# GroupNorm attention on eight cores: score products regrouped by rows, two blocks at a time, three score banks

## The chip, the cores and the metric

The kernel runs on all eight cores of one Trainium2 chip, one image on each core; the cores share no work. The metric is the time of the slowest core in microseconds of device time, the median of several executions.

## The reference, cut to what matters

```python
# x: (8, 384, 32, 32) f32, a core takes one image: C = 384 channels, N = 1024 tokens
def gn(v, G=32, eps=1e-05):              # GroupNorm without weights
    ...
tokens = gn(x).reshape(B, C, N).transpose(0, 2, 1)
qkv = (tokens @ w_qkv.T).reshape(B, N, 3, 8, 48).transpose(2, 0, 3, 1, 4)
q, k, v = qkv[0], qkv[1], qkv[2]         # 8 heads of 48
attn = softmax(einsum('bhnd,bhmd->bhnm', q, k) * 48 ** -0.5)
out = einsum('bhnm,bhmd->bhnd', attn, v).transpose(0, 2, 1, 3).reshape(B, N, C)
return x + (out @ w_proj.T + b_proj).transpose(0, 2, 1).reshape(B, C, H, W)
```

## The kernel before, in words

To come near float32 with float16 products, a factor is kept as a high and a low float16 part. A projection is a sum of three products: high times high, high times low, low times high. The scores have all four.

**Score blocks.** The unit of the main loop is a score block `g` of 128 keys by 512 queries: 8 heads x 2 halves of the queries x 8 tiles of keys = 128 blocks (`STEPS`). A block is made by two products into one bank of PSUM (`scores`, L470 to L485): L484 over 97 rows (the head's 48 rows of high keys twice, against high queries and low queries, and a row with the shift), L485 over 96 rows (low keys twice). `assemble_q` and `assemble_k` (L306 to L315) bring the rows of a head together with DMAs from SP: `qx` holds 48 rows of high queries, 48 of low ones and the shift row; `kx` holds the keys twice, in both parts. A head that lies in one tile of 128 channels needs four copies, heads 2 and 5 lie in two tiles and need eight. ScalarE turns a block into exponentials in float32 (`exp`, L613), whose upper halves are read as bfloat16 (`p_hi`); the rest (`p_low` on VectorE, L785, or the same on GpSimd, L975) is the low part. `DVE_PAIRS` says which pairs of blocks VectorE takes: up to block 96 the pairs 0, 8, 16, ..., later every fourth block and then more often. `values` (L487 to L502) multiplies both parts with the values, eight short products a block, six blocks (`LAG`) behind the scores.

**Maxima.** The shift of a query is its largest score. One head ahead of the scores (`FIRST` = 14 slots), `max_chunk` (L453 to L468) makes, per 128 queries, two products with the high parts of the keys: q times the difference of the keys' halves (`k_diff`, L762), and q times the second half. ScalarE takes the Relu of the first (`relu`, L635) and VectorE adds the second and takes the maximum over the row (`block_max`, L771). For head 0 the operands lie in 48 rows of `qk`, high parts alone; for the others the products go over 96 rows of `qx` and `kx`, both parts of q. After four of these VectorE scales the four columns (`half_maxima`, L779), TensorE turns them (`max_turn`, L442; the first half by L440), VectorE copies the row (L751, the first by L749), and SP sends it into `qx` (`row`, L320). The first block of each half waits for that row.

**Further work of TensorE** is placed by hand in slots, the list `AUX` (L67 to L73): the rest of the q/k units (nine products of 512 columns each), V units (nine of 192 columns), the turns of the maxima and of the output. Their results leave through two PSUM banks in turn (`aux_ps`), emptied by ScalarE (`aux_high`, L605, L607) and VectorE (`aux_out`, L740, L743, L751). Slot `s` of the loop at L553 issues the scores of block `s - 14`, one maximum's product, the units of the slot, and the values of block `s - 20`. ScalarE (L652), VectorE (L892) and GpSimd (L971) walk the same slots, each queue strictly in order.

**Banks of PSUM**: two for scores, two for values, two for maxima, two for the other units; eight in all. A block's first product waits for the exponential two blocks before.

**Output of a half** (8 blocks): ScalarE copies the part of low products (`out_vlow`), VectorE adds and takes the reciprocal (`normalise`), GpSimd divides (`divide`, L962), ScalarE rounds (`out_high`) and GpSimd subtracts for the low part (`out_low`, L969). At the end `first_shares` and `last_shares` project, and SP stores.

**Head of the kernel.** GpSimd writes constants, among them the shift unit into one row of `kx` of every head (L947); VectorE makes the GroupNorm statistics and the normalised input (`h_norm`, L719), and TensorE computes the first four q/k units (`first_qk_units`), once L543 has seen four constants.

Of the kernel before, what the change touches and what calls it, by code (L numbers as in the profile page):

```python
# [6 lines left out]
def groupnorm_attention_kernel(nc: bass.Bass, x, w_qkv_t, w_proj_t, bias, out):  # L7
# [16 lines left out]
    P, CT, N = x.shape  # L24
# [21 lines left out]
    XR = 2 * D  # L46
# [13 lines left out]
    BEFORE = -2  # L60
# [10 lines left out]
    TURN_SLOT = [FIRST + HS * heads + LAG + DRAIN + 2 for heads in (-(-(t + 1) * P // D) for t in range(CT - 1))]  # L71
    AUX += [(TURN_SLOT[t] + 2 * part, "turn", 2 * t + part) for t in range(CT - 1) for part in range(2)]
    AUX.sort()  # L73
    V_LOW_SLOT = 1
    PROJ_SLOTS = (31, 36, 44)
# [4 lines left out]
    AUX_IN_SLOT = {}  # L80
    for slot, kind, i in AUX:
        AUX_IN_SLOT.setdefault(slot, []).append((kind, i))

    OTHER_BANKS = [AUX_NUMBER["qk", NH + half] for half in range(NH)]

    def free_before(n):

        after_others = OTHER_BANKS[-1] < n <= OTHER_BANKS[-1] + RING
        return 0 if n < RING or n in OTHER_BANKS else n - RING + 1 - (len(OTHER_BANKS) if after_others else 0)

    def emptied_in(slot, kind):

        return slot + (1 if kind == "max_turn" else 2)

    AUX_EMPTIED = {}
    for slot, kind, i in AUX:
        if slot != BEFORE:
            AUX_EMPTIED.setdefault(emptied_in(slot, kind), []).append((kind, i))
    assert all(later[0] >= emptied_in(*use[:2]) for use, later in zip(AUX, AUX[RING:]) if use[0] != BEFORE)
    order = [(emptied_in(slot, kind), kind != "max_turn") for slot, kind, _ in AUX if slot != BEFORE]  # L100
    assert order == sorted(order)
# [14 lines left out]
    def half_done(g, delay):  # L116

        g -= LAG + NT - 1 + delay
        return g // NT if g >= 0 and g % NT == 0 and g < STEPS else None
# [10 lines left out]
    HEAD_DMAS = [2 * len(head_pieces(u, 0)) + 2 * len(head_pieces(u, CT)) for u in range(HEADS)]  # L130

    ctx = ExitStack()
    with ctx:
# [217 lines left out]
        def _(pe):  # L351
# [118 lines left out]
            def scores(g):  # L470
# [10 lines left out]
                if g >= RING:  # L481
                    pe.wait_ge(p_ready, g - RING + 1)
# [530 lines left out]
```

## Time and profile before

| | us |
|---|---|
| median of 3 runs (205.90 to 206.04) | 205.93 |
| the profiled execution | 207.84 |
| span of its slowest core (core 6) | 206.4 |
| spans of the other cores | 203.5 to 204.3 |
| PE busy on core 6 | 185.7 (90%) |
| DVE busy | 141.7 (69%) |
| ACT busy | 134.6 (65%) |
| POOL busy | 131.1 (64%) |

PE is TensorE, PEld its weight loads, DVE VectorE, ACT ScalarE, POOL GpSimd, SP the queue that issues DMAs. A span runs from the first to the last instruction of a core. TensorE's matmuls overlap, so a row's duration is longer than the distance to the next start.

### The profile page before, as it was taken

How to read it: one execution, taken by the hardware profiler on the slowest of the kernel's cores; microseconds unless marked ns; L12 is line 12 of the kernel's file. 1: busy time of each engine (PE TensorE's matmuls, PEld its weight loads, DVE VectorE, ACT ScalarE, POOL GpSimd, SP SyncE). 2: the span in 40 equal slices, each digit the busy share in tenths (PEclk: the TensorE clock that was granted, in tenths of full speed). 3: DMA queues.
4: the chain of work that ended last, by engine and by line, in shares of the span. 5: the costliest groups of instructions: out<-in, count | busy, mean ns of one | idle time of the engine just before them, and what ended most of it. 6: DMA issues, size and time to landing. Idle time of an engine off the chain costs nothing.

```text
span 206.4 us, 4914 instructions; the slowest of 8 cores (203.5 to 206.4 us)
## 1 busy us (share of the span) xinstructions
PE 185.7 (90%) x1832; PEld 109.5 (53%) x1832; DVE 141.7 (69%) x338; ACT 134.6 (65%) x274; POOL 131.1 (64%) x137
## 2 busy tenths in 40 slices
PE   0069978999999999999999999999999899999990
PEld 0056434553567565656566666655556446566550
DVE  3569988548458656678657497677767678979362
ACT  2059483257578868686767878787978786766210
POOL 8900050005729678689777999989999985894100
PEclk9999999599999999999999999999999999999999
DMA  6991016100114240000014404000000000000044
GB/s 129 268 320 46 2 38 154 40 0 0 43 24 109 61 97 20 3 3 0 5 38 79 115 5 112 0 3 3 3 0 3 0 3 0 3 2 3 0 152 154
DMA packets 6303, 10.55 MB, mean 51 GB/s; under 512 B 1160, under 2 KB 2312, under 8 KB 6280
## 3 DMA queue, kind: packets, MB, share of 16 engines
q1 hardware_dynamic: 6280, 10.24, 18.7%
q8 instruction: 14, 0.23, 0.5%
q14 instruction: 9, 0.07, 0.1%
HBM read 3.93 MB, written 1.57 MB: 27 GB/s over the span
## 4 chain that ended last, share of the span: by engine, by line
PE 80%; DMA 6%; DVE 5%; ACT 3%; SPq 2%; POOL 1%; issue 1%; DVEq 0%; ACTq 0%; POOLq 0%
PE sm_ps L467 13%; PE score_ps L484 13%; PE score_ps L485 13%; PE o_ps L498 11%; PE aux_ps L365 8%; PE aux_ps L354 7%; PE o_ps L500 5%; DMA p_f<-w_qkv_t 5%; DMA qx<-max_t 2%; PE o_ps L402 1%; PE score_ps L528 1%; PE aux_ps L528 1%; PE o_ps L528 1%; PE score_ps L365 1%; SPq L324 1%; ACT qk L605 1%
## 5 line engine op out<-in xcount | busy, mean ns | idle before, releaser
L975 POOL TENSOR_TENSOR p_lo<-p_f 128x512 f16<-128x512 f32 x86 | 99.7, 1182 | 30.3 <-ACT p_f L613 29.9
L613 ACT ACTIVATE p_f<-score_ps 128x512 f32<-128x512 f32 x128 | 76.6, 605 | 30.1 <-PE score_ps L485 28.5
L771 DVE CUSTOM_DVE_ANT_0 pair_max<-sm_ps,excess 128x512 bf16<-128x512 f32 x64 | 44.1, 689 | 42.6 <-ACT excess L635 33.7
L498 PE MATMUL o_ps<-v_sb,p_f 128*128 128x97 f16 x512 | 52.4, 205 | 0.0
L500 PE MATMUL o_ps<-v_sb,p_lo 128*128 128x49 f16 x512 | 49.5, 184 | 0.0
L484 PE MATMUL score_ps<-qx,kx 97*128 97x512 f16 x128 | 48.3, 377 | 1.2 <-DMA qx<-max_t 0.7
L485 PE MATMUL score_ps<-qx,kx 96*128 96x512 f16 x128 | 48.5, 379 | 0.0
L498 PEld LDWEIGHTS o_ps<-v_sb,p_f 128*128 128x128 bf16 x512 | 41.7, 97 | 12.0 <-DVE p_lo L785 0.2
L500 PEld LDWEIGHTS o_ps<-v_sb,p_lo 128*128 128x128 f16 x512 | 38.9, 96 | 11.3
L635 ACT ACTIVATE excess<-sm_ps 128x512 f32<-128x512 f32 x64 | 38.3, 598 | 9.4 <-PE sm_ps L467 9.4
L785 DVE TENSOR_TENSOR p_lo<-p_f 128x512 f16<-128x512 f32 x42 | 39.5, 952 | 1.2 <-ACT p_f L613 1.2
L467 PE MATMUL sm_ps<-kx,qx 96*128 96x512 f16 x56 | 21.2, 378 | 0.0
L467 PE MATMUL sm_ps<-k_diff,qx 96*128 96x512 f16 x56 | 21.1, 378 | 0.0
L969 POOL TENSOR_TENSOR o_lo<-o_n,o_hi 128x192 f16<-128x192 f32 x15 | 10.4, 693 | 8.4 <-ACT o_hi L625 8.4
L484 PEld LDWEIGHTS score_ps<-qx,kx 97*128 97x128 f16 x128 | 12.3, 96 | 2.4 <-DMA qx<-max_t 0.9
L955 POOL TENSOR_SCALAR x_res<-x_res,bias_sb 128x1024 f32<-128x1024 f32 x3 | 3.3, 1121 | 15.3 <-DVE wqkv_lo L715 15.3
L962 POOL TENSOR_TENSOR o_n<-o_sum,o_den 128x192 f32<-128x192 f32 x15 | 9.5, 635 | 5.4 <-DVE o_den L793 5.4
L354 PE MATMUL aux_ps<-wqkv_hi,h_hi 128*128 128x192 f16 x48 | 12.4, 259 | 0.3 <-DVE qk L740 0.3
L485 PEld LDWEIGHTS score_ps<-qx,kx 96*128 96x128 f16 x128 | 12.3, 96 | 0.5
L354 PE MATMUL aux_ps<-wqkv_hi,h_lo 128*128 128x192 f16 x48 | 12.5, 260 | 0.0
L354 PE MATMUL aux_ps<-wqkv_lo,h_hi 128*128 128x192 f16 x48 | 12.4, 258 | 0.0
L365 PE MATMUL aux_ps<-h_hi,wqkv_hi 128*128 128x512 f16 x30 | 10.9, 392 | 0.0
(138 smaller groups left out, 242.2 us busy)
## 6 DMA issues: line engine op xcount, KB each, us to landing
kx<-qk SPq DMA_DIRECT2D x12, 192.0 KB, 3.3
p_f<-w_qkv_t SPq DMA_DIRECT2D x3, 576.0 KB, 9.4
x_res<-x SPq DMA_DIRECT2D x6, 256.0 KB, 6.0
out<-x_res SPq DMA_DIRECT2D x6, 256.0 KB, 2.4
qx<-qk SPq DMA_DIRECT2D x12, 96.0 KB, 2.3
wp_st<-w_proj_t SPq DMA_DIRECT2D x1, 576.0 KB, 11.2
kx<-qk SPq DMA_DIRECT2D x4, 128.0 KB, 2.5
qx<-qk SPq DMA_DIRECT2D x4, 64.0 KB, 2.0
```

The costliest lines, as they stand in the source:

```text
L354: mm = nc.tensor.matmul(ps_ap, lhs, rhs, start=(n == 0), stop=(n == len(terms) - 1))
L365: mm = nc.tensor.matmul(bank[:], (wqkv_hi, wqkv_lo)[w][:, t, o], (h_hi, h_lo)[h][:, t, c], start=(first and n == 0), stop=(last and n == l ...
L467: nc.tensor.matmul(sm_ps[second][:], q[:, nt * P:(nt + 1) * P], k[:, tokens(1)] if second else k_diff[0:rows, u % 2, :], start=True, stop= ...
L484: nc.tensor.matmul(score_ps[g % RING][:], kx[u][0:XR + 1, 0, m], qx[u][0:XR + 1, c], start=True, stop=False)
L485: nc.tensor.matmul(score_ps[g % RING][:], kx[u][0:XR, 1, m], qx[u][0:XR, c], start=False, stop=True).then_inc(score_full, 1)
L498: nc.tensor.matmul(bank[:, q * VW:q * VW + 2 * D + 1], p_hi[:, r, c], v_sb[:, mt, u, 0:2 * D + 1], start=(mt == 0 and q == 0), stop=False, ...
L500: mm = nc.tensor.matmul(bank[:, q * VW + D:q * VW + 2 * D + 1], p_lo[:, r, c], v_sb[:, mt, u, D:2 * D + 1], start=False, stop=(mt == NT - ...
L613: nc.scalar.activation(p_f[:, g % PRING, :], score_ps[g % RING][:], ACT.Exp, scale=SCALE).then_inc(p_ready, 1)
L635: nc.scalar.activation(excess[:, k % 2, :], sm_ps[0][:], ACT.Relu).then_inc(excess_ready, 1)
L771: nc.vector.tensor_tensor_reduce(pair_max[:, k % 2, :], sm_ps[1][:], excess[:, k % 2, :], 1.0, LEAST, ALU.add, ALU.max, max_row[:, n % 2, ...
L785: nc.vector.tensor_tensor(p_lo[:, r, :], p_f[:, r, :], p_hi[:, r, :], ALU.subtract).then_inc(plo_dve, 1)
L975: nc.gpsimd.tensor_tensor(p_lo[:, r, :], p_f[:, r, :], p_hi[:, r, :], ALU.subtract).then_inc(plo_pool, 1)
```

## The change

The low and high parts are laid out anew. The opening product of a block goes over 112 rows: high keys and queries in rows 0 to 47, the shift row at 48 and rows of zeros up to 63, low keys against high queries in rows 64 to 111 (head 0: 113 rows, with the shift row at 96). The closing product takes high keys and low queries in rows 0 to 47 alone; the product of the low parts is no longer formed. A maximum's product takes high parts of both in rows 64 to 111 (`qx`, and a new tensor `qk2`), for head 0 still rows 0 to 47. The loops of TensorE, ScalarE and VectorE go over periods of two slots. There are three score banks and one bank for the other units, which before the first score share the third score bank. ScalarE does a period's Relu ahead of its exponentials. The slots of the units move, two more V units stand ahead of the first score, and `out_low` moves from GpSimd to VectorE. GpSimd writes 17 constants in place of 8.

```diff
-    XR = 2 * D
+    SCORES = 3
+    UP = 64
+    KD = UP + D
+    SHIFT_ROW = [UP + 32] + [D] * (HEADS - 1)
+    FIRST_SHIFT = SHIFT_ROW[0]
...
-    AUX += [(NT * (n + 1) + (n > 0), "max_turn", n) for n in range(HALVES)]
-    AUX += [(s, "v", i) for i, s in enumerate((3, 5, 9, 11, 13, 14, 20, 23, 27, 30, 38, 46, 54, 62, 70, 84))]
-    AUX += [(s, "qk", QK_BEFORE + i) for i, s in enumerate((-1, 1, 18, 21, 34, 42, 50, 58))]
+    AUX += [(NT * (n + 1), "max_turn", n) for n in range(HALVES)]
+    AUX += [(s, "v", i) for i, s in enumerate((2, 4, 6, 7, 10, 11, 12, 14, 26, 30, 38, 46, 54, 62, 66, 70))]
+    AUX += [(s, "qk", QK_BEFORE + i) for i, s in enumerate((-2, 0, 18, 22, 34, 42, 50, 58))]
...
-        kx = [sb(f"kx{u}", [P, 2, N], F16) for u in range(HEADS)]
+        kx = [sb(f"kx{u}", [P, N], F16) for u in range(HEADS)]
+        qk2 = [sb(f"qk2_{u}", [P, N], F16) for u in range(HEADS)]
...
-        score_ps = [ps(f"score_ps{i}") for i in range(RING)]
+        score_ps = [ps(f"score_ps{i}") for i in range(SCORES)]
-        aux_ps = [ps(f"aux_ps{i}") for i in range(RING)]
+        aux_ps = ps("aux_ps")
...
-        CONSTS = 4 + HEADS
+        CONSTS = 4 + 1 + 2 * HEADS
...
-            return qx[u][0:XR, :], kx[u][0:XR, 0, :]
+            return qx[u][UP:KD, :], qk2[u][UP:KD, :]
...
             def assemble_q(u):
+                sp.wait_ge(const_done, rows_ready(u))
                 for tile, p0, n, r in head_pieces(u, 0):
-                    for part, to in ((0, r), (1, D + r)):
-                        sp.dma_start(qx[u][to:to + n, :], qk[p0:p0 + n, part, tile, :]).then_inc(asm_done[u], 16)
+                    sp.dma_start(qx[u][r:r + n, :], qk[p0:p0 + n, 0, tile, :]).then_inc(asm_done[u], 16)
+                    sp.dma_start(qk2[u][r:r + n, :], qk[p0:p0 + n, 1, tile, :]).then_inc(asm_done[u], 16)
+                for tile, p0, n, r in upper_pieces(u, 0):
+                    sp.dma_start(qx[u][r:r + n, :], qk[p0:p0 + n, 0, tile, :]).then_inc(asm_done[u], 16)
             def assemble_k(u):
                 for tile, p0, n, r in head_pieces(u, CT):
-                    for to in (r, D + r):
-                        sp.dma_start(kx[u][to:to + n, :, :], qk[p0:p0 + n, :, tile, :]).then_inc(asm_done[u], 16)
+                    sp.dma_start(qk2[u][UP + r:UP + r + n, :], qk[p0:p0 + n, 0, tile, :]).then_inc(asm_done[u], 16)
+                    sp.dma_start(kx[u][r:r + n, :], qk[p0:p0 + n, 0, tile, :]).then_inc(asm_done[u], 16)
+                for tile, p0, n, r in upper_pieces(u, CT):
+                    sp.dma_start(kx[u][r:r + n, :], qk[p0:p0 + n, 1, tile, :]).then_inc(asm_done[u], 16)
...
-            def scores(g):
+            def open_scores(g):
...
+                if g >= SCORES:
+                    pe.wait_ge(p_ready, g - SCORES + 1)
+                rows = KD + 1 if SHIFT_ROW[u] > UP else KD
+                nc.tensor.matmul(score_ps[g % SCORES][:], kx[u][0:rows, mt * P:mt * P + P], qx[u][0:rows, tokens(half)], start=True, stop=False)
+
+            def close_scores(g):
+                nc.tensor.matmul(score_ps[g % SCORES][:], kx[u][0:D, mt * P:mt * P + P], qk2[u][0:D, tokens(half)], start=False, stop=True)\
+                    .then_inc(score_full, 1)
...
-            for s in range(min(AUX_IN_SLOT.keys() - {BEFORE}), FIRST + STEPS):
+            for s in range(FIRST_PERIOD, FIRST + STEPS, 2):
                 g = s - FIRST
                 if g >= 0:
-                    scores(g)
-                if 0 <= s < STEPS:
-                    max_chunk(s)
-                for kind, i in AUX_IN_SLOT.get(s, []):
-                    aux(kind, i)
+                    open_scores(g)
+                    open_scores(g + 1)
+                for half in range(2):
+                    if g >= 0:
+                        close_scores(g + half)
+                    if 0 <= s < STEPS:
+                        max_chunk(s + half)
+                for kind, i in AUX_IN_PERIOD.get(s, []):
+                    if kind != "max_turn" or i == 0:
+                        aux(kind, i)
                 if g >= LAG:
-                    values(g - LAG)
...
+                    for f in (g - LAG, g + 1 - LAG):
+                        values(f)
+                        if f in SHARE_AFTER:
+                            first_shares(*SHARE_AFTER[f])
+                for kind, i in AUX_IN_PERIOD.get(s, []):
+                    if kind == "max_turn" and i > 0:
+                        aux(kind, i)
...
@@ ScalarE's loop
+                if 0 <= s < STEPS:
+                    relu(s // 2)
                 if 0 <= g < STEPS:
                     exp(g)
-                if s < STEPS and s % 2 == 0:
-                    relu(s // 2)
+                    exp(g + 1)
...
-                half = half_done(g, 1)
+                half = half_done(g, 0)
                 if half is not None:
                     out_vlow(half)
...
@@ VectorE's loop
-                for kind, i in AUX_EMPTIED.get(s, []):
+                for kind, i in AUX_IN_PERIOD.get(s - 2, []):
                     if kind == "max_turn":
                         aux_out(kind, i)
...
+                if 0 <= s < STEPS:
                     block_max(s // 2)
-                    if s % NT == NT - 1:
+                    if s % NT == NT - 2:
                         half_maxima(s // NT)
...
+                for f in (g - 2, g - 1):
+                    if 0 <= f < STEPS and low_by_dve(f):
+                        p_low(f)
+                for kind, i in AUX_IN_PERIOD.get(s, []):
+                    if kind != "max_turn":
+                        aux_out(kind, i)
...
+                half = half_done(g, 3)
+                if half is not None:
+                    if half == HALVES - 1:
+                        last_copy(0)
+                    out_low(half)
...
@@ GpSimd
+            nc.gpsimd.memset(kx[0][FIRST_SHIFT:FIRST_SHIFT + 1, :], SHIFT_UNIT).then_inc(const_done, 1)
             for u in range(HEADS):
-                nc.gpsimd.memset(kx[u][XR:XR + 1, 0, :], SHIFT_UNIT).then_inc(const_done, 1)
+                nc.gpsimd.memset(kx[u][32:UP, :], SHIFT_UNIT).then_inc(const_done, 1)
+                nc.gpsimd.memset(qx[u][32:UP, :], 0.0).then_inc(const_done, 1)
...
-            def out_low(n):
-                u, half = divmod(n, NH)
-                pool.wait_ge(ohi_ready, n + 1)
-                nc.gpsimd.tensor_tensor(o_lo[:, q, c], o_n[:, n % 2], o_hi[:, q, c], ALU.subtract).then_inc(olo_ready, 1)
```

## Rows read from the trace of the kernel before

**Rows 1.** Cores: span and mean granted TensorE clock.

```profile
core 0: 203.9 us, clock 1.000
...
core 6: 206.4 us, clock 0.982
```

**Rows 2.** Timeline, core 0, PE, blocks 86 and 87: start us, us, engine, line.

```profile
152.18 0.38 PE L484 MATMUL score_ps<-qx,kx 97*128 97x512 f16 x1
...
152.61 0.38 PE L467 MATMUL sm_ps<-kx,qx 96*128 96x512 f16 x1
...
153.11 0.38 PE L484 MATMUL score_ps<-qx,kx 97*128 97x512 f16 x1
```

**Rows 3.** Timeline, core 0, PE: first products of blocks 0, 48, 96, 112.

```profile
42.49 0.38 PE L484 MATMUL score_ps<-qx,kx 97*128 97x512 f16 x1
...
105.03 0.38 PE L484 MATMUL score_ps<-qx,kx 97*128 97x512 f16 x1
...
154.96 0.38 PE L484 MATMUL score_ps<-qx,kx 97*128 97x512 f16 x1
...
172.76 0.38 PE L484 MATMUL score_ps<-qx,kx 97*128 97x512 f16 x1
```

**Rows 4.** Groups by line, core 0: xcount | busy us, mean ns | idle before.

```profile
L975 POOL TENSOR_TENSOR p_lo<-p_f 128x512 f16<-128x512 f32 x86 | 99.7, 1181 | 28.0 <-ACT p_f L613 27.6
...
L771 DVE CUSTOM_DVE_ANT_0 pair_max<-sm_ps,excess 128x512 bf16<-128x512 f32 x64 | 44.1, 688 | 40.9 <-ACT excess L635 32.0 <-issue 7.8 <-PE sm_ps L467 1.0
...
L785 DVE TENSOR_TENSOR p_lo<-p_f 128x512 f16<-128x512 f32 x42 | 39.5, 951 | 1.2 <-ACT p_f L613 1.2
```

**Rows 5.** Timeline, core 0, PE: 48 rows between 96 and 97.

```profile
44.31 0.38 PE L485 MATMUL score_ps<-qx,kx 96*128 96x512 f16 x1
...
44.63 0.39 PE L467 MATMUL sm_ps<-qk 48*128 48x512 f16 x1
...
44.95 0.39 PE L484 MATMUL score_ps<-qx,kx 97*128 97x512 f16 x1
```

**Rows 6.** Timeline, core 0, ScalarE, and the product that waited for it.

```profile
44.73 0.60 ACT L613 ACTIVATE p_f<-score_ps 128x512 f32<-128x512 f32 x1 [0.31 <-PE score_ps L485]
...
142.22 0.59 ACT L613 ACTIVATE p_f<-score_ps 128x512 f32<-128x512 f32 x1
...
142.88 0.38 PE L484 MATMUL score_ps<-qx,kx 97*128 97x512 f16 x1
...
150.64 0.59 ACT L635 ACTIVATE excess<-sm_ps 128x512 f32<-128x512 f32 x1
151.11 0.60 ACT L613 ACTIVATE p_f<-score_ps 128x512 f32<-128x512 f32 x1
```

**Rows 7.** Timeline, core 0: a row's copy and the product behind it.

```profile
145.42 0.20 DVE L751 COPY max_t<-aux_ps 4x128 f16<-4x128 f16 x1
...
147.28 0.39 PE L484 MATMUL score_ps<-qx,kx 97*128 97x512 f16 x1 [0.33 <-DMA qx<-max_t]
```

**Rows 8.** Timeline, core 0, DMA issues of SP: the keys of head 2.

```profile
57.77 2.59 SPq L315 DMA_DIRECT2D kx<-qk  x4
```

**Rows 9.** Timeline, core 0, head of the kernel.

```profile
2.94 7.20 POOL L947 MEMSET kx<- 1x1024 f16 x8
...
11.24 0.56 PE L418 MATMUL aux_ps<-mean_var,group_mean 128*128 128x1 f32 x2 [11.24 <-DVE mean_var L842]
...
15.05 2.45 DVE L719 TENSOR_SCALAR h_f<-x_res,gn 128x512 f32<-128x512 f32 x4
```

**Rows 10.** Timeline, core 0, VectorE: key differences and low parts.

```profile
41.55 0.41 DVE L762 TENSOR_TENSOR k_diff<-kx 96x512 f16<-96x512 f16 x1
...
120.61 0.96 DVE L762 TENSOR_TENSOR k_diff<-kx 96x512 f16<-96x512 f16 x1
...
126.01 1.48 DVE L785 TENSOR_TENSOR p_lo<-p_f 128x512 f16<-128x512 f32 x1
...
141.87 0.68 DVE L785 TENSOR_TENSOR p_lo<-p_f 128x512 f16<-128x512 f32 x1
```

More of the change, by code:

```diff
@@ L73, in groupnorm_attention_kernel @@
+    AUX += [(s, "v", i) for i, s in enumerate((2, 4, 6, 7, 10, 11, 12, 14, 26, 30, 38, 46, 54, 62, 66, 70))]
+    AUX += [(s, "qk", QK_BEFORE + i) for i, s in enumerate((-2, 0, 18, 22, 34, 42, 50, 58))]
+    TURN_PERIOD = [(FIRST + HS * heads + LAG + DRAIN + 1) // 2 for heads in (-(-(t + 1) * P // D) for t in range(CT - 1))]
+    AUX += [(2 * TURN_PERIOD[t] + 4 * part, "turn", 2 * t + part) for t in range(CT - 1) for part in range(2)]
     AUX.sort()
-    V_LOW_SLOT = 1
-    PROJ_SLOTS = (31, 36, 44)
+    V_LOW_SLOT = 0
@@ L78, in groupnorm_attention_kernel @@
+    FIRST_PERIOD = -2
+    PROJ_SLOTS = (30, 36, 44)
     SHARE_AFTER = {STEPS - 15: (0, 0), STEPS - 5: (0, 1), STEPS - 3: (1, 0)}
     AUX_NUMBER = {(kind, i): n for n, (_, kind, i) in enumerate(AUX)}
-    AUX_IN_SLOT = {}
-    for slot, kind, i in AUX:
[L82 to L101, printed above, removed]
+    LAST_OTHER = max(n for n, (slot, kind, i) in enumerate(AUX) if slot < FIRST - 2)
@@ new lines, in groupnorm_attention_kernel, with free_before @@
+    BANK_OF = []
+    for n, (_, kind, i) in enumerate(AUX):
+        if (kind, i) in (("qk", NH), ("qk", NH + 1)):
+            BANK_OF.append(("score", i - NH))
+        elif (kind, i) in (("gn", 1), ("qk", 1)) or QK_BEFORE + 2 <= n <= LAST_OTHER and n % 2 == 1:
+            BANK_OF.append(("score", SCORES - 1))
+        else:
+            BANK_OF.append(("aux", 0))
+    def free_before(n):
+        return max((m + 1 for m in range(n) if BANK_OF[m] == BANK_OF[n]), default=0)
+    AUX_IN_PERIOD = {}
@@ L128, in head_pieces, with upper_pieces @@
         return got
-    HEAD_DMAS = [2 * len(head_pieces(u, 0)) + 2 * len(head_pieces(u, CT)) for u in range(HEADS)]
+    def upper_pieces(u, first_tile):
+        got = []
+        for tile, p0, n, r in head_pieces(u, first_tile):
+            cut = min(max(SHIFT_ROW[u] - UP - r, 0), n) if SHIFT_ROW[u] > UP else n
+            got += [(tile, p0, cut, UP + r)] + ([(tile, p0 + cut, n - cut, UP + r + cut + 1)] if cut < n else [])
+        return got
+    HEAD_DMAS = [sum(2 * len(head_pieces(u, tile)) + len(upper_pieces(u, tile)) for tile in (0, CT)) for u in range(HEADS)]
     ctx = ExitStack()
@@ L439, in aux @@
                         for q in range(QT):
[L440 removed]
+                            mm = nc.tensor.matmul(bank[0:FIRST_SHIFT + 1, q * P:(q + 1) * P], first_neg[:, q, :], ident[:], start=True, stop=True)
                     else:
@@ L645, in _ @@
             w_square(V)
-            for kind, i in AUX_IN_SLOT[BEFORE]:
+            for kind, i in AUX_IN_PERIOD[BEFORE]:
                 if (kind, i) in HIGHS:
@@ L975, in _ @@
                     nc.gpsimd.tensor_tensor(p_lo[:, r, :], p_f[:, r, :], p_hi[:, r, :], ALU.subtract).then_inc(plo_pool, 1)
-                half = half_done(g, 2)
-                if half is not None:
+                half = half_done(g - 1, 1)
+                if half is not None and half < HALVES - 1:
                     divide(half)
-                half = half_done(g, 4)
-                if half is not None:
-                    out_low(half)
 def build_program(nc, x_shape, wqkv_shape, wproj_shape, bias_shape):
```

91 lines of the change are left out of this document (40 added, 51 removed).

## The prediction

> **What bounds the kernel now.** I read the cores first, then TensorE's order of time, because matmuls are pipelined and their starts tell more than their busy time. Core 6 alone shows a reduced granted clock (0.982), and it ends 2.5 us after core 0, which had the full clock [rows 1]. The profiled execution took 207.84 us for core 6's span of 206.4, so 1.4 us lie around the span; the other seven spans (203.5 to 204.3) with that 1.4 end at 205.7 at most, close to the median shown, 205.93. So I work on core 0's trace and add the sum to 205.93. In a step of one score block, without other work, two wide products start 0.43 us apart (0.216 each), and the next step starts 0.93 after this one: three wide products, 0.65, and eight short ones for the values, 0.28 [rows 2]. Nothing idles in that, so TensorE is the bound. From the first score block (42.49) to the 49th the stage takes 62.5 us, from there to the 97th 49.9, from there to the 113th 17.8, and 31 remain [rows 3]. A second engine is near: in the first 96 blocks GpSimd makes six of every eight low parts at 1.18 us, 7.1 us, beside a TensorE time of some 7.6 for eight blocks that hold no projection [rows 4].
>
> **The new period on TensorE.** Two blocks take two opening products over all rows (0.43), twice a closing product beside a maximum's product, and two blocks' values (0.56). The trace has products over 48 rows (head 0's maxima) between wider ones: there the next start comes 0.32 us later, when the height falls and when it rises, instead of 0.216 [rows 5]. Each period pays that 0.10 twice. No row shows two products in different rows of the array at once. The lag in a pair lies between nothing and a whole start, 0.216; I take 0.05, near the lower end, since the two share neither rows nor bank. It shows once per period, as the first pair's lag runs beside the second's closing product. Period: 0.43 + 0.10 + 0.43 + 0.05 + 0.10 + 0.56 = 1.67, against 1.86 now.
> The Trainium skill, TensorE: Matmul & The Clock Gate, section Part 3: Packing small matmuls, has matmuls in different row groups run concurrently, their starts about 4 ns apart; by it the period would be 1.63. No run here shows it yet.
>
> **The loop through ScalarE.** With three banks the second opening product of a period waits for the first exponential of the period before, and ScalarE now does that period's Relu ahead of it, which waits for the maximum's product. From that product's start: 0.42 to ScalarE's start (44.31 to 44.73), 0.47 from a Relu to the exponential behind it, 0.60 for the exponential, 0.07 until TensorE starts, 0.31 to the closing product, 0.05 to the next maximum's product: 1.92 us [rows 5, 6]. So a period behind a short one costs 1.92, not 1.67, and more than today's 1.86. A V unit (nine products of 192 columns, 0.75 at 0.216 per 512) or a q/k unit (nine of 512, 1.94) in the period before hides the loop.
>
> **The row chain.** The first product of each half of a head waits for a row of shifts. Its copy (L751) now stands on VectorE behind a block maximum and both low parts of the pair 8k. From block 8k's start: 1.67 for the period, 0.53 + 0.24 + 0.05 to the next maximum's product (with the loop's wait), 0.42, 0.60, 0.03 and 0.77 to the end of the block maximum, 1.90 for two low parts: 6.2 us [rows 4]. From the copy to the first product are 1.86 in the trace, where that product did wait for the row [rows 7]. So eight blocks take at least 8.1; blocks 64 to 95 now take some 8.05 per eight (a share of the 49.9 in rows 3).
>
> **Sum, stage by stage.** Blocks 0 to 47: the first eight take 2.24 + 1.31 + 3.65 + 1.67 = 8.9 (a V unit in the first period, a q/k unit in the third, no values before the seventh block, and head 0's maxima share no period). Each further eight holds both units: 4 x 1.67 + 0.2 for a row's transpose + 0.75 + 1.94 + 0.3 of loop = 9.9. That is 58.4, and 0.3 for a row behind SP: heads 2 and 5 go from eight copies to twelve, the others from four to six (head 0 to eight), at 0.65 an issue, and one row is queued behind head 2's keys, which issue 1.3 longer [rows 8]. Against 62.5: **-3.8**. Elsewhere SP idles between rows, so its further issues cost nothing; that cover is gone only where keys and a row come together.
> Blocks 48 to 95: 8.7 (two V units), 8.6, and 4 x 8.1 = 49.7 against 49.9: **-0.2**. Blocks 96 to 111: VectorE has four low parts (3.8) and four maxima (3.1) in eight blocks, and with the rest, now with the subtraction taken from GpSimd, 8.3 to 8.9, about as long as now: **0**. From block 114 seven periods have no maxima to share with but pay both changes of height, 7 x 0.2: **+1.4**. Ahead of the first score two more V units (1.5) stand among the maxima, less some changes of height and a stall that they fill: **+1.0**.
> GpSimd's constants: 17 memsets in place of 8, 0.9 each, so they end at 18.2, not 10.1. TensorE's first wait now asks for the ninth, at 11.0, just ahead of its first product at 11.2: nothing, and 0.2 of cover [rows 9]. But VectorE normalises from 15.05, and the projections wait for that. Nothing shows such an operation beside a memset. One row against another, a key difference took 0.41 with GpSimd idle and 0.96 beside it; a low part 0.68 at best and 0.95 in the mean [rows 4, 10]. Ends: 0, and one memset ahead of each piece, which brings the third tile's cast 2.8 later and the products 1.8, after the 1.0 they can absorb. I take the nearer row, the low parts: five operations x 0.27 = 1.4, half absorbed: **+0.7**.
> Total -3.8 - 0.2 + 1.4 + 1.0 + 0.7 = -0.9: **205.0 us**.
> The Trainium skill, SBUF — State Buffer, section Who interferes with whom, has VectorE's tensor_scalar in its two-port mode and a GpSimd operation block each other for a whole instruction. By that rule the memset term is 1.8 and the sum 206.1; the key difference at 0.96 agrees with it for an operation that reads, and no row has a memset in that place.
>
> **Rivals.**
> *VectorE comes late (slower).* The second maximum's product, now in the middle of TensorE's period, waits for the block maximum before it, and both this and the row's copy stand behind a pair of low parts. For it: a low part can take 1.48 [rows 10], and VectorE gets GpSimd's subtraction. Against: the early eights are 9.9 long and forgive it. Price: a pair of 1.48 and 0.95 is 0.5 over the mean, in each of the eight eights from block 48, 4 us: 209.0. It decides where the row's copy starts over 6.2 after its eight's first block.
> *VectorE and GpSimd are relieved (faster).* GpSimd loses 15 subtractions, low parts collide less, and the row chain falls below the loop. Eights without units then take 4 x 1.92 = 7.7: 8.7 + 8.4 + 30.8 for blocks 48 to 95 (-2.0), 16.6 for 96 to 111 (-1.2). With the other terms: 202.0.
> *The memsets block fully.* The head costs 1.8 instead of 0.7: 206.1, and up to 207 if TensorE's clock falls in the wait.
> *The pairs do not overlap (the change does not do what it says).* Each of 55 periods is 2 x 0.216 - 0.05 longer, 2.05, and TensorE stays the bound: 55 x 0.19 = 10.5, and 1.4 + 1.0 + 0.7: about 219. Against it: the operands lie in disjoint rows, and each closing product has its maximum's product right behind it.
>
> **From cases to numbers.** A measurement of this kernel tells about 0.2% (0.4 us) from no change. The forecast case has 0.45 (203.5 to 206.3: 0.29 faster, 0.09 same, 0.07 slower), VectorE late 0.19, relieved 0.19, memsets full 0.11 (0.03 same, 0.08 slower), no overlap 0.06. So faster 0.48, same 0.12, slower 0.40. Both signs hold much; the likeliest case's own range is 203.5 to 206.3. The range takes in all but the case without overlap and the outer tails: 201.3 to 209.3.
>
> **What would show it.** Closing and maximum's products under 0.06 apart at the start; 0.31 from an opening to a closing start; periods of 1.9 in which TensorE waits for p_f ahead of the second opening; eights of 9.9, later of 8.1 with a wait for max_t's row; 0.81 per block after the last maximum; the first projection not over 0.7 later. I am wrong if eights without units fall to 7.0 (no loop), if starts in a pair stay 0.216 apart, or if the projections start over 2 us later.

## The result, and the profile after

The changed kernel takes **268.86 us** (median of 4 runs, 268.46 to 269.3) against 205.92 of the kernel before in the same comparison: ratio 1.3057, 95% interval 1.3034 to 1.308. The forecast was 205.0 with a range of 201.3 to 209.3, so it missed by 64 us and on the wrong side. The profiled execution took 268.98 us; its spans are 262.3 to 267.3.

The cores after (to be read beside [rows 1]):

```profile
core 0: 266.7 us, clock 0.865
...
core 3: 267.3 us, clock 0.879
```

The clock's records begin only at 24.2 us on core 0 (at 19.9 before); until then the profile prints 1.00, so these means tell nothing of the head of the kernel.

What TensorE waited for, after, core 3 (us in total, times, longest):

```profile
PE aux_ps L393 <- DVE max_t L797: 15.8, 5, 3.4
PE sm_ps L495 <- DVE max_row L818: 11.6, 8, 2.1
PE aux_ps L446 <- DVE mean_var L887: 11.5, 1, 11.5
PE aux_ps L382 <- DVE max_t L797: 5.7, 2, 3.4
PE aux_ps L478 <- DVE max_t L797: 3.4, 1, 3.4
```

The third row is the start, as before. The first, fourth and fifth are one wait, 24.9 us in eight places: a q/k unit (L393), a V unit (L382) or a turn of the output (L478) needs the one spare bank, in which the turned maxima still stand until VectorE copies them out (L797). The second is another: a maximum's second product waits for the block maximum before it (L818). No wait for a DMA is in the list. One of the eight places, from the timeline of VectorE, TensorE and GpSimd on core 3 (start us, us, engine, line):

```profile
93.90 0.69 DVE L818 CUSTOM_DVE_ANT_0 pair_max<-sm_ps,excess 128x512 bf16<-128x512 f32 x1 [0.78 <-ACT excess L680]
...
94.52 2.95 DVE L832 TENSOR_TENSOR p_lo<-p_f 128x512 f16<-128x512 f32 x2
97.39 1.19 DVE L856 TENSOR_TENSOR o_lo<-o_n,o_hi 128x192 f16<-128x192 f32 x1
98.50 0.20 DVE L797 COPY max_t<-aux_ps 4x128 f16<-4x128 f16 x1
```

```profile
94.00 0.22 PE L470 MATMUL aux_ps<-ident,max_neg 128*4 128x128 f16 x1
...
94.73 0.39 PE L519 MATMUL score_ps<-qk,kx 48*128 48x512 f16 x1
94.74 0.39 PE L495 MATMUL sm_ps<-k_diff,qx 48*128 48x512 f16 x1
94.96 0.38 PE L519 MATMUL score_ps<-qk,kx 48*128 48x512 f16 x1
94.97 0.38 PE L495 MATMUL sm_ps<-qk,qx 48*128 48x512 f16 x1
98.76 0.61 PE L393 MATMUL aux_ps<-h_hi,wqkv_hi 128*128 128x512 f16 x1 [3.42 <-DVE max_t L797]
```

```profile
94.44 5.04 POOL L1018 TENSOR_TENSOR p_lo<-p_f 128x512 f16<-128x512 f32 x4 [1.78 <-ACT p_f L658]
```

The maxima are turned at 94.00. VectorE first makes both low parts of the pair, in 2.95 us beside GpSimd's own (a single one can take 0.68, [rows 10]), then o_lo, 1.19; it empties the bank at 98.50, and TensorE stands still for 3.42 us. In its next stretch, from 98.6, it runs at half its clock. The same stretch in windows (columns: us, then busy us of PE, PEld, DVE, ACT, POOL, granted clock, DMA share, GB/s):

```profile
88.40:95.20 6.80, 6.68 (x81) 3.46 (x80) 4.48 (x12) 5.71 (x14) 3.27 (x4) 1.00 0.09 25
95.20:98.60 3.40, 0.14 (x2) 0.00 (x0) 3.40 (x4) 1.57 (x3) 3.40 (x4) 0.85 0.00 0
98.60:102.10 3.50, 3.34 (x8) 1.16 (x9) 0.71 (x3) 0.00 (x0) 0.88 (x1) 0.50 0.00 0
102.10:105.50 3.40, 3.40 (x37) 1.83 (x36) 0.75 (x1) 1.52 (x4) 0.00 (x0) 0.66 0.00 0
```

The q/k unit's products start 0.43 us apart there (0.216 in [rows 2]). So this wait is paid once, and then up to once more.

Where VectorE's time went, after, core 3 (xcount | busy, mean ns), to be read beside [rows 4]:

```profile
L832 DVE TENSOR_TENSOR p_lo<-p_f 128x512 f16<-128x512 f32 x42 | 51.4, 1264 | 1.2 <-ACT p_f L658 1.2
...
L856 DVE TENSOR_TENSOR o_lo<-o_n,o_hi 128x192 f16<-128x192 f32 x16 | 14.8, 927 | 5.9 <-ACT o_hi L670 5.9
```

A low part costs 1264 ns there, not 951, and the subtraction taken from GpSimd 927.

The sum of it, against core 3's span: 24.9 + 11.6 = 36.5 us of waits, at most half of the 65 us at 1.2 GHz (32) and about 3 at the start make 72 at most; 63 were measured. The clock is the loose term. Half of such a stretch is lost only where TensorE would have run without a stop, and some of it lies inside the waits: from 95.20 to 98.60 TensorE stands still while the clock is already down to 0.85 in the mean. To what each part comes is what the runs had to tell.

### The profile page after: what moved, and what is told of

Read it like the earlier page. It is cut to its first block and busy times, and to the rows that moved or that the text cites. A ratio compares the mean times of both kernels' runs of the same rounds, so it can differ in the third digit from the quotient of the medians.

```text
span 267.3 us, 4952 instructions; the slowest of 8 cores (262.3 to 267.3 us)
## 1 busy us (share of the span) xinstructions
PE 207.9 (78%) x1832; PEld 103.1 (39%) x1832; DVE 173.3 (65%) x353; ACT 136.3 (51%) x274; POOL 130.0 (49%) x131
## 5 line engine op out<-in xcount | busy, mean ns | idle before, releaser
L658 ACT ACTIVATE p_f<-score_ps 128x512 f32<-128x512 f32 x128 | 69.3, 599 | 9.5 <-PE score_ps L519 9.5
L818 DVE CUSTOM_DVE_ANT_0 pair_max<-sm_ps,excess 128x512 bf16<-128x512 f32 x64 | 43.9, 685 | 38.4 <-ACT excess L680 34.5
L832 DVE TENSOR_TENSOR p_lo<-p_f 128x512 f16<-128x512 f32 x42 | 51.4, 1264 | 1.2 <-ACT p_f L658 1.2
L513 PE MATMUL score_ps<-qx,kx 112*128 112x512 f16 (+1 forms) x128 | 47.5, 435 | 2.1 <-ACT p_f L658 0.4
L519 PE MATMUL score_ps<-qk,kx 48*128 48x512 f16 x128 | 43.0, 418 | 0.0
L495 PE MATMUL sm_ps<-qk,qx 48*128 48x512 f16 x56 | 23.4, 418 | 10.9 <-DVE max_row L818 10.9
L393 PE MATMUL aux_ps<-h_hi,wqkv_hi 128*128 128x512 f16 x24 | 12.8, 535 | 17.9 <-DVE max_t L797 15.8
L495 PE MATMUL sm_ps<-k_diff,qx 48*128 48x512 f16 x56 | 23.8, 426 | 0.0
L856 DVE TENSOR_TENSOR o_lo<-o_n,o_hi 128x192 f16<-128x192 f32 x16 | 14.8, 927 | 5.9 <-ACT o_hi L670 5.9
L519 PEld LDWEIGHTS score_ps<-qk,kx 48*128 48x128 f16 x128 | 7.3, 96 | 27.9 <-issue 27.8
L513 PEld LDWEIGHTS score_ps<-qx,kx 112*128 112x128 f16 (+1 forms) x128 | 10.9, 105 | 10.7 <-ACT p_f L658 8.4
L382 PE MATMUL aux_ps<-wqkv_hi,h_hi 128*128 128x192 f16 x39 | 10.3, 264 | 6.0 <-DVE max_t L797 5.7
L393 PE MATMUL aux_ps<-h_lo,wqkv_hi 128*128 128x512 f16 x24 | 12.4, 516 | 0.0
```

Of the source, the lines that this page charges most:

```text
L393: mm = nc.tensor.matmul(bank[:], (wqkv_hi, wqkv_lo)[w][:, t, o], (h_hi, h_lo)[h][:, t, c], start=(first and n == 0), stop=(last and n == l ...
L495: nc.tensor.matmul(sm_ps[second][:], q[:, nt * P:(nt + 1) * P], k[:, tokens(1)] if second else diff, start=True, stop=True).then_inc(sm_fu ...
L513: nc.tensor.matmul(score_ps[g % SCORES][:], kx[u][0:rows, mt * P:mt * P + P], qx[u][0:rows, tokens(half)], start=True, stop=False)
L519: nc.tensor.matmul(score_ps[g % SCORES][:], kx[u][0:D, mt * P:mt * P + P], qk2[u][0:D, tokens(half)], start=False, stop=True)\
L658: nc.scalar.activation(p_f[:, g % PRING, :], score_ps[g % SCORES][:], ACT.Exp, scale=SCALE).then_inc(p_ready, 1)
L818: nc.vector.tensor_tensor_reduce(pair_max[:, k % 2, :], sm_ps[1][:], excess[:, k % 2, :], 1.0, LEAST, ALU.add, ALU.max, max_row[:, n % 2, ...
```

## The experiments

Two theories stood first. **A**: TensorE waits because VectorE comes late (bank and block maximum), and its clock falls behind each wait. **B**: products over few rows, or two at a time, bring the clock down themselves. Ratios are to the kernel before, in the same comparison. An eight is one half of a head, 8 blocks or 4 periods. Every kernel below computes all of the reference except c1_narrow.

**a1_units, a2_copy, a4_spread: three ways to the late copy.**

```
a1: AUX "v"  ... 26 -> 28, 66 -> 68;  "qk" 18, 34, 42, 50, 58 -> 20, 36, 44, 52, 60;
    "turn": 2 * TURN_PERIOD[t] + 4 * part -> + 2 + 2 * part
a2: in VectorE's period: block_max, half_maxima, then aux_out("max_turn") of this
    period, then p_low;  the copy at the start of the next period goes
a4: low_by_dve(g):  g % 4 == 0 below block 96  (was the pair 8k, 8k + 1)
```

> From the changed kernel; only the places in the order of the work move: the units (projections of q, k and v) that stood in the period right behind a maximum's transposition, and the turns, come one period later. It computes all of the reference. Theory A (TensorE waits because the one spare bank is emptied late by VectorE, and its clock falls after each such wait): the waits at L393 and L382 for the copy L797, 21 us in all, nearly go, and with them about half of the 63 us at half clock: 268.9 - 21 - 15 = about 233, range 225 to 245. Rival B (the products in the two halves of the rows themselves bring the clock down): the waits go, the clock stays near 0.87: 248 or more. Rival C (VectorE has too much to do, wherever the units stand): the waits move to L495 and L519 and the time stays over 260.

Measured: 258.39 us, ratio 1.2538 (1.2515 to 1.256), clock 0.887 to 0.906. It fits none of the three in number; by kind it is rival C. The waits for the bank are gone, and this stands in their place (core 0):

```profile
PE sm_ps L495 <- DVE max_row L818: 26.3, 15, 2.1
```

VectorE is as late as it was, and the next product that needs it waits, 15 times up to 2.1 us.

> From the changed kernel; one edit on VectorE: the copy of the turned maxima stands right behind the block maximum of the same period, ahead of that period's low parts. Theory A: the same waits go as in the run with moved units, so 225 to 245, and the row's copy starts some 3 us earlier; where TensorE's transposition, which stands last in its period, is now late for VectorE, VectorE waits up to 1 us and block maxima come later, which would show as L495 waits and a time near 250. Rival B: 248 or more with the clock near 0.87. Rival C: over 260.

Measured: 234.05 us, ratio 1.1353 (1.1281 to 1.1426), clock 0.920 to 0.941. As theory A has it: one line moved gives back 35 of the 63 us. What is left (core 0):

```profile
PE sm_ps L495 <- DVE max_row L818: 16.8, 14, 2.0
```

> From the changed kernel; VectorE takes one single block in four (blocks 0, 4, 8, ...) below block 96 in place of one pair in eight, so it never has two low parts back to back there, and just as many in all. Theory A: each copy and each block maximum comes 1.26 us earlier in the bad periods; the waits of 2.0 to 3.4 us shrink to 0.7 to 2.1: 268.9 - 8 x 1.26 - 8 x 1.26 and about 10 of clock = about 239, range 232 to 252. Rival C (VectorE's load, not its order): no change within 3 us. Rival D (the low parts cost 1.26 because they run beside GpSimd's): they get shorter than 1.1 when alone, and L832 falls below 47 us in sum.

Measured: 242.58 us, ratio 1.1778 (1.1757 to 1.1798). As theory A has it. Rival D fell: single low parts still took 1196 ns each, 49.5 us in sum, as GpSimd makes its own beside them (86 of them, 1188 ns each).

**a5_lower: no pair can overlap, on the changed kernel.**

```
max_operands(u):  return qx[u][0:D, :], kx[u][0:D, :]      # was [UP:KD] of qx and qk2
k_diff rows 0:D for every head
```

> From the changed kernel; the maxima's products take their operands from the lower rows (the true halves of q and k there), so no two products can run beside each other. Same result, same instructions, same places. Theory A (the waits set the time, not the products): each period's two pairs cost 0.22 more each, 0.45 per period in the periods without a wait, less in the others: 268.9 + 10 = about 279, range 270 to 290. Rival B (the packed products bring the clock down): the clock returns to over 0.95 and the time falls by 20 or more, below 250. Where the time stays within 2 us, the pairs bring nothing here.

Measured: 306.57 us, ratio 1.4886 (1.4861 to 1.491), clock 0.754 to 0.785. Rival B has the wrong sign, and theory A's 279 is 28 short. The windows of core 0 show where it goes:

```profile
184.00:226.00 42.00, 42.00 (x246) 17.18 (x245) 18.68 (x44) 17.41 (x36) 19.02 (x19) 0.50 0.00 1
226.00:269.00 43.00, 43.00 (x260) 18.55 (x258) 21.53 (x47) 18.44 (x38) 17.86 (x17) 0.50 0.01 1
270.00:290.00 20.00, 20.00 (x218) 10.44 (x216) 11.16 (x24) 9.10 (x21) 5.96 (x6) 1.00 0.01 2
```

The clock falls behind a wait of 1.5 us and then stays at half for 85 us in which TensorE never stands still (42.00 of 42.00 busy). It is full again behind the last maximum's product (265.1).

**c1_narrow: is it the 48 rows?** Asked of the kernel before.

```
max_operands(u):  return qx[u][0:D, :], kx[u][0:D, 0, :]   # was 0:XR, 96 rows
rows = D in max_chunk, k_diff and key_differences of every head
```

It leaves the low half of q out of the maxima.

> From the kernel before the change: the maxima's products and the key differences of heads 1 to 7 take 48 rows in place of 96 (the low half of q is left out of the maxima). No other instruction changes. Theory N (a stream of products over few rows brings TensorE's clock down even where it never waits): the clock falls well under 0.95 from head 1 on and the time rises by 10 or more. Rival (only waits bring it down): no change within 0.5 us of 205.9.

Measured: 224.92 us against 206.06, ratio 1.0919 (1.0895 to 1.0944), clock 0.996 to 1.000. Neither theory: the clock stays, and the time rises by 18.9 us all the same. TensorE's timeline on core 0 shows it in three rows:

```profile
155.10 0.38 PE L485 MATMUL score_ps<-qx,kx 96*128 96x512 f16 x1
155.42 0.39 PE L467 MATMUL sm_ps<-kx,qx 48*128 48x512 f16 x1
155.73 0.22 PE L498 MATMUL o_ps<-v_sb,p_f 128*128 128x97 f16 x1
```

From the 96 rows to the 48 it is 0.32 us, and from there to the values 0.31; with 96 rows both are 0.216. Twice 0.10 in each of the 112 blocks of heads 1 to 7 is 22 us, of which 18.9 show. So narrow products alone don't bring the clock down; each change of height costs 0.10, as the forecast had it from [rows 5].

**b1_mend, b2_olow, b3_lower: VectorE on time.**

```
b1: a2's copy; low_by_dve(g): g % 4 == 2 below block 96;
    GpSimd: rows of heads 0 and 1, x_res bias, then rows of heads 2 to 7;
    TensorE's first wait: the 4 constants
b2: b1, and out_low for halves 0 to 14 back on GpSimd
b3: b1, and the maxima's operands in the lower rows, as in a5
```

> From the changed kernel, three edits: VectorE's copy of the turned maxima right behind the block maximum; VectorE's low parts below block 96 those of blocks 2, 6, 10, ... one at a time, which fall into periods without o_lo, copy or normalising; GpSimd's fills of the rows of heads 2 to 7 behind its bias additions. It computes all of the reference. Theory A (late VectorE, then the clock): L495's 16.8 us of the run with the copy first nearly go, the 29 us at half clock too (half of it as time), the head gives 2 back: 234 - 14 - 12 - 2 = about 206, range 203 to 213. If out_low on VectorE (1.19 each) is enough to be late alone, 215 to 222.

Measured: 214.9 us, ratio 1.0431 (1.04 to 1.0462), clock 0.968 to 0.984. Two us over the upper end for theory A, just under the branch in which o_lo is late by itself. The waits at L495 are 5.4 us in 5 places (core 0), from 16.8 in 14. A low part of VectorE's takes 990 ns now, o_lo 727.

> The kernel with three edits, and o_lo back on GpSimd (as before the change), three periods behind the end of its eight. If the last lateness of VectorE is o_lo's 1.19: 2 to 8 us below the kernel with three edits. If GpSimd is as full then (7 low parts of 1.03 to 1.48, a division of 0.50 and this 0.69 per eight of 9.9 us): no change or up to 3 slower, with TensorE waiting at L533.

Measured: 211.93 us, ratio 1.0301 (1.0266 to 1.0336). As the first branch: 3.0 below b1.

> The kernel with three edits, with the maxima's operands in the lower rows, so that no pair can overlap: against it this tells what the pairs give once VectorE is on time. By the products alone: 64 periods x 2 x 0.22 = 28 us slower, about 234. If the clock goes down with it as in the kernel after the change (half clock from block 88 on with TensorE never waiting), then 255 or more; if that was only the aftermath of the waits, the half clock does not come and it is 234.

Measured: 230.61 us, ratio 1.1174 (1.1131 to 1.1216), near the 234. The pairs are worth 15.7 us in this frame. Not all of it is products: b3's cores end between 221.4 and 227.6 us, and the first to end has the highest clock:

```profile
core 2: 221.4 us, clock 0.985
```

Core 2 of b1 took 209.1 at 0.976, so the pairs alone give about 12 us, 0.22 in each of the 56 paired periods. A period that nothing holds up takes 2.05 us in b3 and 1.62 in b1; an eight without units takes 8.6 against 7.7, for there b1 is held by the loop through ScalarE. The rest is the clock: core 0 stood at 0.50 from 175 to 198 us with TensorE busy for 23.00 of 23.00, again behind one wait (1.39 us) and again until the maxima end.

**d1_exp, d2_all: the loop through ScalarE, and two long pieces on VectorE.**

```
d1: b2, and on ScalarE   exp(g); relu(s // 2); exp(g + 1)     # was relu first
d2: d1, and on VectorE   w_low(ALL_PROJ) behind block_max;
                         aux_out("turn") ahead of p_low
```

> From the kernel with three edits and o_lo on GpSimd (211.9 us): on ScalarE the exponential of the first block of a period stands ahead of the ReLU, one line moved. Theory L (the steady eights of 7.68 us, 1.92 per period, are the loop second opening product, closing product, ReLU, exponential, next second opening product): they fall to TensorE's own 1.67 to 1.75 per period, 6.7 to 7.0 per eight; with 5 eights quite bound by it and the others partly, 3 to 6 us less: about 207. Rival (the block maximum, which stands behind the ReLU, comes 0.6 later, and VectorE is the next late one): L495's waits rise above 4.1 us and the time stays at 211 or rises.

Measured: 217.54 us, ratio 1.0544 (1.0524 to 1.0565): 5.6 above b2, 5.0 by the two ratios. In time the rival has it. Its sign shows only in part: the waits at L495 are 2.8 us on core 0 and 4.3 on core 6, and those of the maxima's turn for the V units' bank (L470) rise from 1.1 to 3.2. The eights without units stay at 7.7 us, those with both units take 10.1 in place of 9.8, and the timeline of core 0 shows how the gain is lost:

```profile
144.78 0.69 DVE L819 CUSTOM_DVE_ANT_0 pair_max<-sm_ps,excess 128x512 bf16<-128x512 f32 x1
...
145.27 0.38 PE L519 MATMUL score_ps<-qk,kx 48*128 48x512 f16 x1
...
145.54 0.39 PE L495 MATMUL sm_ps<-qk,qx 48*128 48x512 f16 x1
```

The ReLU comes later, so does the block maximum, and the second maximum's product waits for that and starts 0.27 behind its partner: the pair is split. The spans of this one execution say something more:

```profile
core 0: 209.5 us, clock 0.996
...
core 6: 215.5 us, clock 0.967
```

Both cores wait 1.17 us at 91.4. Core 0's clock stays, core 6's falls; windows of core 0, then of core 6, right behind it:

```profile
92.70:96.10 3.40, 3.40 (x30) 1.65 (x32) 2.06 (x4) 1.04 (x3) 3.10 (x4) 1.00 0.00 0
```

```profile
92.70:96.10 3.40, 3.40 (x10) 1.13 (x10) 1.54 (x3) 0.07 (x1) 3.02 (x4) 0.58 0.00 0
```

The time of a kernel is that of its slowest core, so a wait that costs some cores nothing still costs the kernel.

> The kernel with the exponential first, and two more orders on VectorE: the low half of the projection's weights (1.9 us in one piece) behind the block maximum of its period in place of ahead of it, and the copies of o's turned parts ahead of the low parts. Takes away one wait of 1.2 and one or two of 1.5 us near the end, and the 3.4 us at half clock behind each: 2 to 5 below the run with the exponential first. If the end is set by the projection's shares and not by these, under 1. If all goes as theory A and L have it, 203 to 206: no more than the kernel before.

Measured: 209.4 us, ratio 1.0141 (1.0108 to 1.0174): 8 below d1, more than expected, since with the long waits most falls of the clock go too (0.989 to 1.000 in the profiled execution). It is 3.4 above the upper end of the 203 to 206 by theories A and L together.

**d3_late: VectorE late in the kernel before.**

```
if s < STEPS and s % NT == 5:      # ahead of block_max
    twice: tensor_reduce(extra, wp_st, 960 floats, max)
```

> From the kernel before the change: in one place per eight VectorE gets two more instructions (reductions over 960 floats, about 1.0 us each; their result is not used), ahead of a block maximum. No pairs, no single bank, no fills. Theory A (a late VectorE alone makes TensorE wait and its clock fall after it): 16 block maxima come 1 to 1.6 us late, TensorE waits as often, some 40 us run at half clock: 205.9 + 20 + 15 = about 240, range 225 to 255. Rival (the old order with its two spare banks and 96-row products bears it): the waits stay below 1 us each, the clock over 0.95, under 220.

Measured: 219.39 us, ratio 1.0647 (1.0605 to 1.0689), clock 0.976 to 0.992. The rival has the time, by a little, and the clock, though not the waits below 1 us. VectorE gets 36.7 us more to do (32 x 1146 ns), where the change gave it 14.8 for o_lo and 11.9 for slower low parts, and TensorE waits only 8.4 us for it, 13 times, 1.5 at the most. So a late VectorE costs the old order 13 us. The other 50 belong to the new order, where two low parts, o_lo, a copy and a block maximum stand in one row; that is an inference from the two kernels, as d3 delays the block maxima alone.

**d4_order, d5_moved, a3_fills: what is left.**

```
d4: d2 with ScalarE's order as in the changed kernel (relu, exp, exp)
d5: d4 and a1's places of the units and turns
a3: the changed kernel with b1's edit on GpSimd and TensorE's first wait alone
```

> The kernel with three edits and o_lo on GpSimd (211.9 us), with the two orders on VectorE of the last run (the weights' low half behind its block maximum, the turned parts' copies ahead of the low parts), but with ScalarE's ReLU ahead again as in the changed kernel. If those two orders gave the 8 us between the two runs with the exponential first, and the exponential first cost the 0.5 to 5 that it seems to: 204 to 208. If the exponential first was worth something once VectorE is on time, it is over 209.4.

Measured: **205.06 us** (204.13 to 206.53, 12 runs) against 206.04, ratio **0.995** (0.9925 to 0.9974). As expected, 0.5% faster than the kernel before and 6.9 below b2, which is what the two orders on VectorE give. TensorE's waits for VectorE's block maxima are 2.8 us in 4 places (core 0), the clock of core 0 is 0.999. A period without a unit, timeline of its core 0:

```profile
129.62 0.89 PE L513 MATMUL score_ps<-qx,kx 112*128 112x512 f16 x2
130.44 0.39 PE L519 MATMUL score_ps<-qk,kx 48*128 48x512 f16 x1
130.44 0.39 PE L495 MATMUL sm_ps<-k_diff,qx 48*128 48x512 f16 x1
130.67 0.38 PE L519 MATMUL score_ps<-qk,kx 48*128 48x512 f16 x1
```

The two products of a pair start together; 0.23 later comes the next pair; the opening pair takes 0.89 in place of 0.59, which is the wait for the exponential, and the closing products come every 1.92 us (130.44, 132.36).

> The same, with the units and turns moved off the period behind a maximum's transposition as well. If the one spare bank still costs where VectorE is on time (waits of 0.3 to 0.9 at L393, L382 and L470), 1 to 3 us below the run without; if the bank costs nothing then, within 1 us of it. The turn one period later may cost up to 1 near the end.

Measured: 208.03 us, ratio 1.0093 (1.0068 to 1.0118): 3.0 above d4. Neither branch: once VectorE is on time the bank costs nothing that these moves give back, and the moves themselves cost. On core 0 the cost lies in blocks 0 to 47, 60.0 us against 58.2, and the later stages are within 0.3 of d4's; by what wait stays open.

> The changed kernel with one edit: GpSimd's fills of the rows of heads 2 to 7 stand behind its bias additions, and TensorE's first wait asks for the constants alone. Theory A: h_f's four pieces take near 2.5 us again in place of 5.1, the first projection starts 1 to 1.5 earlier and the first score some 3 to 4 us earlier; the rest stays: 264 to 266. If the fills were hidden: within 1 us of 268.9.

Measured: 266.19 us, ratio 1.2909 (1.2878 to 1.294), 2.7 below the changed kernel (3.0 by the two ratios), just over the range. h_f on core 3, changed kernel and then this one (duration ns min/median/max, first and last start):

```profile
L765 DVE TENSOR_SCALAR h_f<-x_res,gn x4: 529/804/3245, 15.3 to 19.7; 128x512 f32<-128x512 f32 x2, 128x1024 f32<-128x1024 f32 x2
```

```profile
L765 DVE TENSOR_SCALAR h_f<-x_res,gn x4: 541/675/806, 15.8 to 17.5; 128x512 f32<-128x512 f32 x2, 128x1024 f32<-128x1024 f32 x2
```

The 3245 ns are those of the first piece, of 512 columns. VectorE's row and the last of GpSimd's fills, changed kernel, core 3:

```profile
15.31 5.14 DVE L765 TENSOR_SCALAR h_f<-x_res,gn 128x512 f32<-128x512 f32 x4
17.34 0.94 POOL L996 MEMSET qx<- 32x1024 f16 x1
```

The first piece ends at 18.56, just behind that fill (18.28). TensorE pays more than the wait, as its products of 512 columns stay 0.43 apart (half clock) until 24.2 us on core 0, where the kernel before has 0.216 from 19.9:

```profile
23.40 0.63 PE L393 MATMUL aux_ps<-h_hi,wqkv_lo 128*128 128x512 f16 x1
23.83 0.57 PE L393 MATMUL score_ps<-h_hi,wqkv_lo 128*128 128x512 f16 x1
24.23 0.38 PE L393 MATMUL aux_ps<-h_hi,wqkv_lo 128*128 128x512 f16 x1
24.45 0.38 PE L393 MATMUL score_ps<-h_hi,wqkv_lo 128*128 128x512 f16 x1
```

The first projection is 1.5 us later than before, the 36th 3.2.

## Why the prediction was wrong

The time split into the forecast's stages, core 0, from the first opening products of blocks 0, 48, 96 and 112 (before: [rows 3]):

```profile
47.26 0.60 PE L513 MATMUL score_ps<-qx,kx 113*128 113x512 f16 x2
...
135.93 0.38 PE L513 MATMUL score_ps<-qx,kx 112*128 112x512 f16 x1
...
209.05 0.60 PE L513 MATMUL score_ps<-qx,kx 112*128 112x512 f16 x1
...
230.16 0.38 PE L513 MATMUL score_ps<-qx,kx 112*128 112x512 f16 x1
```

```profile
44.26 0.38 PE L513 MATMUL score_ps<-qx,kx 113*128 113x512 f16 x1
...
102.44 0.38 PE L513 MATMUL score_ps<-qx,kx 112*128 112x512 f16 x1
...
150.75 0.38 PE L513 MATMUL score_ps<-qx,kx 112*128 112x512 f16 x1
...
168.55 0.38 PE L513 MATMUL score_ps<-qx,kx 112*128 112x512 f16 x1
```

The first fence is the changed kernel, the second d4_order. In us:

| stage | before | forecast | after | d4_order |
|---|---|---|---|---|
| to the first score | 42.5 | 44.2 | 47.3 | 44.3 |
| blocks 0 to 47 | 62.5 | 58.7 | 88.7 | 58.2 |
| blocks 48 to 95 | 49.9 | 49.7 | 73.1 | 48.3 |
| blocks 96 to 111 | 17.8 | 17.8 | 21.1 | 17.8 |
| from block 112 | 31.1 | 32.5 | 36.5 | 33.1 |

- **The step that failed is the row chain**, and with it the rival of a late VectorE. The forecast put the copy of the turned maxima "behind a block maximum and both low parts of the pair" and asked only when the row of shifts arrives. The same copy also empties the only spare bank, and the next unit on TensorE, one period later, needs that bank. This wait was in no term: 24.9 us by itself, and a2_copy gave back 35 with the clock behind it. The chain was too short as well: the copy shown above starts at 98.50, 8.9 us after its eight's first block (89.63), where the forecast had 6.2. The diff shows the cause plainly: `aux_ps` has no number any more.
- **"The early eights are 9.9 long and forgive it" was wrong.** Lateness within an eight counts at the next product that needs VectorE, not at the end of the eight: the eights of blocks 0 to 47 took 14.8 on average (88.7 / 6).
- **The rival had the mechanism and the wrong size**, 4 us. It priced a pair at 1.48 and 0.95, once per eight. The pair took 2.95 (both beside GpSimd's), and o_lo, which the forecast moved to VectorE without a price in this chain, 1.19 in the same period. b1 and b2 show the worth of it: 19.2 us for spreading the low parts and moving the fills together, 3.0 more for o_lo.
- **The clock** was in the forecast for the start alone ("if TensorE's clock falls in the wait"). In the main loop it fell behind waits of 1.5 to 3.4 us, 65 us at 1.2 GHz in all.
- **The memset term was mis-sized**: +0.7, with 1.8 as its end; the first score came 3.1 us later than the forecast's on core 0, and a3_fills gave 2.7 back. The first projection was 1.5 late (19.31 against 17.82), and the half clock, which the forecast had as a rival of 1 us at most here, lasted 4.3 us longer. h_f took 5.14 us in place of 2.45 [rows 9]: a fill ahead of each piece was not the worst that could happen. The Trainium skill, SBUF — State Buffer, section Who interferes with whom, has VectorE's two-port tensor_scalar and a GpSimd operation block each other for a whole instruction. The trace agrees that the first piece is held up; but it lost 2.7 us (3245 ns, 546 in a3_fills) and went on only when the last fill had ended, not behind one of 0.94.
- **Right**: the pairs overlap. Their starts are printed at most 0.01 us apart in 109 of d4_order's 114 pairs, where the forecast allowed 0.05, and b3_lower shows 12 us for it. The Trainium skill, TensorE: Matmul & The Clock Gate, section Part 3: Packing small matmuls, gives about 4 ns between such starts, and the trace agrees as far as its 0.01 us tell. Right too: 0.10 for a change of height (c1_narrow), the loop of 1.92 us in a period behind a short one (1.92 in d4_order), 17.8 for blocks 96 to 111, and about +1.4 at the end (+2.0). In blocks 48 to 95 d4_order is at 48.3, nearer to the case of the relieved engines (47.9), as its row's copy no longer stands behind the low parts.

From the changed kernel to d4_order the loss went in these steps, each with the clock that followed it: the copy 35 us, the low parts one at a time together with the later fills 19 (the fills alone 3 in a3_fills), o_lo 3, the two orders on VectorE 7.

So the forecast's -0.9 us came out for a kernel in which VectorE is on time (d4_order: -1.0 by the medians), and the forecast took for granted what the change did not do. Part of the agreement is luck. d4_order has its low parts, o_lo and most fills in other places than the change; its stages miss both ways (+0.1, -0.5, -1.4, 0, +0.6), and core 0 by itself gains 2.3. Its first projection starts at 17.82, as before, so the 0.7 for the memsets is not in it; what stands ahead of the first score costs 1.8 where the forecast had 1.0.

**What stays open.** Why the clock, once down, soon came back in the changed kernel and stayed down for 85 and 23 us in a5_lower and b3_lower, where TensorE never stood still: in both the maxima's products ran alone, not in pairs, and c1_narrow, which has such products too but no long wait, never fell. By what wait d5_moved's places cost 3 us. How much of the 63 us is half clock rather than wait was bounded (at most 32) and not measured by itself. A second spare bank was not tried.

## What to carry to other kernels

When a change takes a buffer away, list every use of the one that is left with the instruction that frees it, and look at what stands ahead of that instruction on its engine, period by period, not as a mean over eight blocks: a small copy behind 4 us of other work cost more than everything that the change saved. When work is moved onto an engine, price it beside its neighbours (0.69 became 0.93 for o_lo, 0.95 became 1.26 for a low part) and ask who waits for the last of the row. A wait of TensorE over 1 us can cost its own length again in clock, and in b3_lower one of 1.39 us was followed by 23 us at half; the slowest of eight cores decides.

## What the runs showed of the hardware

- A 48-row product between taller ones costs TensorE 0.10 us going down and 0.10 coming up, at full clock; 112 such places were worth 18.9 us in c1_narrow.
- Two products in different rows of the array and different banks start together (printed 0.00 to 0.01 us apart), and the next pair 0.23 later.
- The granted clock fell to 1.2 GHz behind all 14 waits of 1.5 to 3.4 us in the changed kernel's loop (core 3), behind 6 of 8 of 1.5 to 2.0 us in a2_copy (core 0), and behind one of 1.17 us on core 6 of d1_exp and not on core 0. In the head, ahead of its first record, the products' distance tells it: 0.43 us at 512 columns, then 0.216.
- Once down, it stayed there for 85 us in a5_lower and 23 in b3_lower under a TensorE that was busy all the time.
- Beside GpSimd's fills of 32 rows (0.94 us each, one behind the other) a 128x512 tensor_scalar of VectorE took 3245 ns and ended with the last of them; without them it took 546.
